# One kernel of a two-block language tower: the routing and linear-attention stages are rearranged on one core

## The edit

- The first stage's sum of embedding rows and output bias into H moves from GpSimd to VectorE.
- The shares of the four picks (`weight`) are no longer worked out in the first route stage, but at the start of VectorE's part of the linear-attention stage (`shares`).
- In both route stages the expert of each block (`expert`, `experti`) is worked out after the one-hot operations instead of before the slots; `chosen`, `ones` and `before` become bfloat16 for the counting matmuls (0 and 1 only).
- The linear-attention stage's first batch is gathered in the order of tiles (its four rows of a tile together), and each of its tiles is added, normalized, transposed and projected by itself.
- The argmax of the second router is taken batch by batch inside the linear-attention stage (`choose`, five VectorE operations on 128x128 elements) instead of over all tiles at the start of the second route stage (six operations, five of them on 128x1024 elements).

```diff
         before = take(P)
-        ones = take(P)
+        ones = take(P, BF16)
+        beforeb = take(P, BF16)
         row_of = take(1)
...
                         ).then_inc(gathered[s * TT + t], 16)
-                    pool.wait_ge(x_ready, pair * 2 + s + 1)
-                    pool.tensor_tensor(H[:, bass.ds((pair * 2 + s) * TT, TT), :], xg[:, s],
-                                       b_o.unsqueeze(1).to_broadcast((P, TT, D)), ALU.add).then_inc(x_kept, 1)
...
+            def keep_rows(b, s):
+                dve.wait_ge(x_ready, b + 1)
+                dve.tensor_tensor(H[:, bass.ds(b * TT, TT), :], xg[:, s], b_o.unsqueeze(1).to_broadcast((P, TT, D)), ALU.add).then_inc(x_kept, 1)
...
                     add_positions(b + 1, 1 - s)
+                keep_rows(b, s)
                 for m in range(4):
...
                 self.rank = te()
-                self.chosen = te()
+                self.chosen = take(NT * E, BF16).rearrange("p (t e) -> p t e", e=E)
                 self.place = te()
...
                 self.start = take(E)
+                self.first = take(E)
                 self.slot = take(NT * K).rearrange("p (t k) -> p t k", k=K)
...
                 link(dve.tensor_tensor(self.start, self.start, self.nblk, ALU.subtract))
-                wide = self.wide[:, 0:N * E].rearrange("p (n e) -> p n e", e=E)
-                link(dve.tensor_tensor(wide, self.start.unsqueeze(1).to_broadcast((P, N, E)),
-                                       count[:, 0:N].unsqueeze(2).to_broadcast((P, N, E)), ALU.is_le))
-                link(dve.tensor_reduce(self.expert, wide, AX.X, ALU.add))
-                link(dve.tensor_scalar(self.expert, self.expert, -1.0, None, ALU.add))
-                link(dve.tensor_copy(self.experti, self.expert))
                 link(dve.tensor_tensor(self.run, self.run, self.total, ALU.subtract))
-                link(dve.tensor_scalar(self.start, self.start, float(P), None, ALU.mult))
-                link(dve.tensor_tensor(self.run, self.run, self.start.unsqueeze(2).to_broadcast((P, E, NT)), ALU.add))
+                link(dve.tensor_scalar(self.first, self.start, float(P), None, ALU.mult))
+                link(dve.tensor_tensor(self.run, self.run, self.first.unsqueeze(2).to_broadcast((P, E, NT)), ALU.add))
                 half = 512 // E
...
                                       self.hi[:, tiles, :].unsqueeze(3).to_broadcast((P, G, K, N)), ALU.is_equal).then_inc(self.hot_ready, 1)
+                E = self.E
+                wide = self.wide[:, 0:N * E].rearrange("p (n e) -> p n e", e=E)
+                link(dve.tensor_tensor(wide, self.start.unsqueeze(1).to_broadcast((P, N, E)),
+                                       count[:, 0:N].unsqueeze(2).to_broadcast((P, N, E)), ALU.is_le))
+                link(dve.tensor_reduce(self.expert, wide, AX.X, ALU.add))
+                link(dve.tensor_scalar(self.expert, self.expert, -1.0, None, ALU.add))
+                link(dve.tensor_copy(self.experti, self.expert))
                 dve.wait_ge(self.listed, NT // G)
...
                 for h in range(parts):
-                    pe.matmul(ps[:, self.within + h, :], before, flat[:, h * 512:(h + 1) * 512], start=True, stop=True)
+                    pe.matmul(ps[:, self.within + h, :], beforeb, flat[:, h * 512:(h + 1) * 512], start=True, stop=True)
                 for h in range(parts):
...
         grank = take(NT * GROUPS5).rearrange("p (t g) -> p t g", g=GROUPS5)
-        wsum = take(NT)
         wx5_in = sem("wx5_in")
...
                 if b == 3:
-                    pe.wait_ge(lists_ready, 3)
+                    pe.wait_ge(lists_ready, 4)
                     d5.pe_count(pe, chosen5, 1)
...
             dve.tensor_copy(countb, count).then_inc(lists_ready, 1)
+            dve.tensor_copy(beforeb, before).then_inc(lists_ready, 1)
             dve.wait_ge(scores_ready, 1)
...
-            link(dve.tensor_tensor(sc, d5.logits, d5.chosen, ALU.mult))
-            link(dve.tensor_reduce(wsum, sc, AX.X, ALU.add))
-            link(dve.tensor_scalar(wsum, wsum, 1e-20, None, ALU.add))
-            link(dve.reciprocal(wsum, wsum))
-            link(dve.tensor_tensor(sc, sc, wsum.unsqueeze(2).to_broadcast((P, NT, E5)), ALU.mult))
-            link(dve.tensor_scalar(sc, sc, 2.5, None, ALU.mult))
-            wide = d5.wide[:, 0:NT * E5].rearrange("p (t e) -> p t e", e=E5)
-            for k in range(K5):
-                link(dve.scalar_tensor_tensor(out=wide, in0=d5.rank, scalar=float(k), in1=sc, op0=ALU.is_equal, op1=ALU.mult))
-                link(dve.tensor_reduce(weight[:, :, k], wide, AX.X, ALU.add))
             gated(4)
...
         passed = sem("passed_too")
+        d5.steps, d5.n = sem("moe_shares"), 0
...
+        def fetch_tiles(pool, a):
+            alone(pool)
+            for s in range(TT):
+                for k in range(K5):
+                    pool.indirect_dma_start(out=back[:, a, s, k, :], out_offset=None, in_=y_dram,
+                                            in_offset=bass.IndirectOffsetOnAxis(ap=at8[:, a, s, k:k + 1].bitcast(U32), axis=0)
+                                            ).then_inc(back_in[a][s][k], 16)
...
+        def shares(dve):
+            link = lambda ins: d5.link(dve, ins)
+            share = d5.run.rearrange("p e t -> p (e t)").rearrange("p (t e) -> p t e", e=E5)
+            wide = d5.total.rearrange("p e t -> p (e t)").rearrange("p (t e) -> p t e", e=E5)
+            wsum = d5.hi[:, :, 0]
+            link(dve.tensor_tensor(share, d5.logits, d5.chosen, ALU.mult))
+            link(dve.tensor_reduce(wsum, share, AX.X, ALU.add))
+            link(dve.tensor_scalar(wsum, wsum, 1e-20, None, ALU.add))
+            link(dve.reciprocal(wsum, wsum))
+            link(dve.tensor_tensor(share, share, wsum.unsqueeze(2).to_broadcast((P, NT, E5)), ALU.mult))
+            link(dve.tensor_scalar(share, share, 2.5, None, ALU.mult))
+            for k in range(K5):
+                link(dve.scalar_tensor_tensor(out=wide, in0=d5.rank, scalar=float(k), in1=share, op0=ALU.is_equal, op1=ALU.mult))
+                link(dve.tensor_reduce(weight[:, :, k], wide, AX.X, ALU.add))
...
         b_r10 = take(E10)
+        best, rev = take(NT), take(E10)
+        weighed = take(TT * E10).rearrange("p (t e) -> p t e", e=E10)
+        rev_ready = sem("rev_ready")
+        choice_steps = sem("choice_steps")
+        chosen10 = sem("chosen10")
         f10 = Front("top")
...
         eps_norm, eps_rms = take(1), take(1)
+        head_sums = sem("head_sums")
+        head_rooted = sem("head_rooted")
+        head_inverse = sem("head_inverse")
+        head_z = sem("head_z")
+        head_turned = sem("head_turned")
+        head_kept = sem("head_kept")
         rms_inverted = sem("rms_inverted")
...
                     fetch_rows(pool, 1 - s, 0, K5)
-            for b in range(3):
+            fetch_index(pool, 0, 0)
+            fetch_tiles(pool, 0)
+            for b in range(1, 3):
                 fetch_index(pool, b, b % 2)
...
                 bank = 4 - 2 * (t % 2)
-                if t == 0:
+                if t == 0 and not first:
                     pe.wait_ge(f9.zT_ready, n + 1)
...
                         mm.then_inc(proj_done, 1)
-            f9.pe(pe, 0, 0)
             pe.wait_ge(w9_in, 96)
...
             for t in range(TT):
+                pe.wait_ge(head_z, t + 1)
+                for k in range(KC):
+                    mm = pe.transpose(ps[:, k, t * P:(t + 1) * P], f9.z[:, 0, t, k * P:(k + 1) * P], ident)
+                mm.then_inc(head_turned, 1)
+                pe.wait_ge(head_kept, t + 1)
                 project(0, 0, t, first=True)
+            pe.wait_ge(head_turned, TT)
+            pe.sem_inc(f9.turned, 1)
             pe.wait_ge(bias_steps, BIAS_STEPS)
...
             act.wait_ge(ones9, 4)
-            f9.act_root(act, 0, 0, eps_norm)
-            f9.act(act, 0, 0, lambda: None)
-            keep(0, 0, range(TT), first=True)
+            for t in range(TT):
+                act.wait_ge(head_sums, t * 2 + 2)
+                act.activation(f9.rstd[:, 0, t:t + 1], f9.mv[:, 0, t, 1:2], ACT.Sqrt, bias=eps_norm).then_inc(head_rooted, 1)
+                act.wait_ge(head_turned, t + 1)
+                act.activation(f9.zT[:, 0, :, t * P:(t + 1) * P], ps[:, 0:KC, t * P:(t + 1) * P], ACT.Copy).then_inc(head_kept, 1)
+                if t >= 1:
+                    keep(0, 0, (t - 1,), first=True)
+            keep(0, 0, (TT - 1,), first=True)
+            act.wait_ge(head_kept, TT)
+            act.sem_inc(f9.rooted, 1)
+            act.sem_inc(f9.zT_ready, 1)
             root_mean_squares(0, 0)
...
             dve.sem_inc(added, 2 * K5 * TT)
+            shares(dve)
+            dve.tensor_scalar(rev, count[:, 0:E10], -1.0, float(E10), ALU.mult, ALU.add).then_inc(rev_ready, 1)
+            dve.wait_ge(rev_ready, 1)
...
+            def choose(b):
+                tiles = bass.ds(b * TT, TT)
+                shape = (P, TT, E10)
```

(50 more changed lines are left out.)

## What the kernel has to compute

```python
# embedding: x = emb[tokens] + pos_enc(S, D); later h = layer_norm(x + attn_out)
# MoE 1 (T = 4096 tokens, E = 16, K = 4, 4 groups of which 2 are kept)
scores = sigmoid(x2d @ router_weight.T)
sc = scores + e_bias[None, :]
...
_, tidx = top_k(masked, K)
tw = take_along_axis(scores, tidx, axis=1)
tw = tw / (sum(tw, axis=-1, keepdims=True) + 1e-20)
tw = tw * 2.5
...
return (routed + shared).reshape(orig_shape)     # h = h + this
# linear attention on layernorm(h)
qkv = x @ W_qkv; q, k, v = split(qkv, 3)
q = relu(split_heads(rmsnorm(q, qn_w))); k = relu(split_heads(rmsnorm(k, kn_w)))
kv = einsum('bhnd,bhne->bhde', k, v)
out = einsum('bhnd,bhde->bhne', q, kv) / (einsum('bhnd,bhd->bhn', q, k.sum(axis=2)) + 1e-6)[..., None]
return out @ W_out + b_out                       # h = h + this
# MoE 2 (E = 32, one pick)
logits = x_flat @ router_w.T + router_b
routed_idx = argmax(logits, axis=-1)
```

## The kernel as it stood

| | |
|---|---|
| time, median of 3 (lowest to highest) | 1894.21 us (1893.02 to 1897.15) |
| profiled execution | 1892.55 us, of which span 1890.5 us |
| busy in the span | PE 83%, PEld 51%, DVE 69%, ACT 49%, POOL 29% |
| first route stage | VectorE from 1058.30 us, the experts' first gather at 1194.70 us |
| linear-attention stage | first instruction 1432.40 us, last VectorE operation starts at 1690.91 us |
| second route stage | VectorE from 1691.35 us, table done about 1738.5 us |

### One profiled run, no edit

How to read it: one execution, slowest core, us unless ns; L and a number is a source line. 1 busy time by engine, 2 the same in 40 slices (tenths; PEclk the granted TensorE clock), 3 DMA queues, 4 the chain that set the end, 5 groups by cost and what they waited for, 6 DMA issues and landing times. The chain is left out here.

```text
span 1890.5 us, 27425 instructions
## 1 busy us (share of the span) xinstructions
PE 1575.3 (83%) x7934; PEld 973.4 (51%) x7935; DVE 1297.3 (69%) x2558; ACT 927.1 (49%) x1722; POOL 553.0 (29%) x589
## 2 busy tenths in 40 slices
PE   5859999999997899999976797799992799962980
PEld 3432333333333456666654454699992577751760
DVE  3748888888883158888888598466664688755332
ACT  3644777777775266666653216333330455512430
POOL 5520000000000113333222000566655777001736
PEclk9987999999998999999996798899996899975995
DMA  3532223222211000000001600355564343021685
GB/s 107 173 136 72 62 73 96 92 60 59 61 35 33 1 1 1 23 23 23 23 23 45 244 1 0 104 171 171 166 151 136 100 121 118 23 85 43 189 152 178
DMA packets 103666, 159.47 MB, mean 84 GB/s; under 512 B 17485, under 2 KB 82125, under 8 KB 102861
## 3 DMA queue, kind: packets, MB, share of 16 engines
q1 hardware_dynamic: 83214, 101.96, 15.9%
q0 software_dynamic: 19200, 52.45, 11.5%
q10 hardware_dynamic: 1152, 3.81, 0.6%
HBM read 101.15 MB, written 56.62 MB: 83 GB/s over the span
## 5 line engine op out<-in xcount | busy, mean ns | idle before, releaser
L639 DVE TENSOR_REDUCE arena<-ps 128x1 f32<-128x512 f32 x512 | 323.0, 684 | 56.3 <-PE ps L431 52.9
L589 ACT ACTIVATE arena<-ps 128x512 f32<-128x512 f32 x512 | 291.4, 599 | 95.8 <-PE ps L457 85.4
L1547 POOL DMA_INDIRECT arena<-z_dram,arena x208 | 200.4, 963 | 237.3 <-DVEq L93 136.2
L457 PE MATMUL ps<-arena 99*128 99x512 bf16 x512 | 194.8, 385 | 3.7 <-DMA arena<-arena 3.6
L431 PE MATMUL ps<-arena 96*128 96x512 bf16 x512 | 181.6, 396 | 16.6 <-DMA arena<-split_dram 16.6
L1798 PE MATMUL ps<-arena 128*128 128x128 f32 x1152 | 142.0, 276 | 0.0
L1888 POOL DMA_INDIRECT arena<-y_dram,arena x128 | 126.9, 991 | 44.1 <-issue 37.6
L467 PE MATMUL ps<-arena 128*32 128x512 f32 x1024 | 136.4, 605 | 1.0 <-ACT arena L589 0.5
L1798 PEld LDWEIGHTS ps<-arena 128*128 128x128 f32 x1152 | 136.0, 193 | 0.1
L1006 PE MATMUL ps<-arena 128*128 128x256 f32 x512 | 115.4, 383 | 13.3 <-ACT arena L1105 13.3
L993 PE MATMUL ps<-arena 128*128 128x512 f32 x256 | 117.2, 612 | 9.9 <-ACT arena L1105 6.8
(11 more groups left out here) (262 smaller groups left out, 3094.5 us busy)
## 6 DMA issues: line engine op xcount, KB each, us to landing
y_dram<-arena SPq DMA_DIRECT2D x104, 256.0 KB, 2.2
arena<-split_dram SPq DMA_DIRECT2D x384, 64.0 KB, 2.3
split_dram<-arena SPq DMA_DIRECT2D x8, 1536.0 KB, 5.4
z_dram<-arena SPq DMA_DIRECT2D x16, 512.0 KB, 3.0
zT_dram<-arena SPq DMA_DIRECT2D x8, 512.0 KB
arena<-zT_dram SPq DMA_DIRECT2D x8, 512.0 KB, 7.2
arena<-in_w_gu SPq DMA_DIRECT2D x1, 4096.0 KB, 19.6
out<-arena SPq DMA_DIRECT2D x16, 256.0 KB, 2.4
```

The costliest lines, as they stand in the source:

```text
L457: pe.matmul(ps[:, 3 + i % 3, :], k6[0:QROWS, r, h, kt * P:(kt + 1) * P], q6[0:QROWS, r, h, :], start=True, stop=True).then_inc(s2_done, 1)
L589: act.activation(pT[:, kt % 2, h, :], ps[:, 3 + (g * 16 + c) % 3, :], ACT.Exp).then_inc(exp_done, 1)
L639: dve.tensor_reduce(nmax[:, qt, h:h + 1], ps[:, i % 3, :], AX.X, ALU.max, negate=True).then_inc(max_done, 1)
L1547: pool.indirect_dma_start(out=self.x[:, s, n, :], out_offset=None, in_=self.source, in_offset=bass.IndirectOffsetOnAxis(ap=self.d.tokens[: ...
```

## Measured

Faster: a run takes 1.1% less time than it did.

The changed kernel takes 1874.5 us (1871.8 to 1877.0) where the kernel before takes 1894.1 us beside it: the ratio is 0.9894, with a 95% interval from 0.9875 to 0.9912. The profiled execution took 1875.4 us, of which the span is 1873.5 us, 17.0 us less than before.

The account below looks back on a forecast made before the run. The kernel is a row of stages with barriers, each part counting by what ends its own stage. Minus 15, 3.5 and 2, plus 1, gives about minus 19.5 us: 1875 us, between 1869 and 1882.

Parts of the forecast that it names:

- the second route stage: Stage where VectorE works alone: argmax, counting matmuls and block experts each save 5 us, together minus 15 us.
- three terms of 5: Second route stage: argmax 6.5 us to about 1.3, 6.88 us counting wait to about 1.7, block experts behind one-hot operations.
- The first route stage: TensorE nearly full; it regains its one wait of 2.40 us and about 1.3 us of counts: minus 3.5 us.
- The first stage: Second batch's gather freed from GpSimd's add, minus 3.4 us; added VectorE operations in later batches, plus 1.4; net minus 2.
- The tile-wise first batch: Linear stage gains almost nothing: projecting 12 us sooner only makes TensorE wait; first scaling stands behind the second batch's rows.
- The shares in the linear-attention stage: The 9 us of shares at the stage's head are caught up while the gathers run.
- The loop with `choose`: Linear-attention loop: `choose` needs 1.3 us where VectorE idled 1.13 us; plus 1 us in all.
- The way to the other side: Shares delay linear head 9 us, `choose` and added sums cost full length: plus 27.7 against minus 18.5, 1903 us; slower 0.03.

## Review

### Why the prediction was right, and where its steps were off

The forecast was 1875 us, between 1869 and 1882; the kernel takes 1874.5 us. Its sum was 19.5 us and so is the difference of the medians. That it fits to the tenth is luck: some terms were off, 1.6 us of the profiled difference lie in a stretch that the sum did not contain, and the second expert stage, which it did not contain either, took anything from 105.1 to 112.2 us in executions of the same code.

**The main cause is the second route stage.** VectorE works alone there, so every operation and every wait that leaves it shortens the program. The stage went from 47.7 to 32.9 us, -14.8 us, of the 17.0 us by which the profiled span shrank. The forecast was -15, in three terms of 5: the argmax taken per batch (6.6 us became 1.6), the counting matmuls in bfloat16 (VectorE's wait of 6.88 us became 2.12), and the experts of the blocks moved behind the one-hot operations (5.1 us of work that now fills a wait, 6.19 us before and 1.28 after). With only these three undone and all else kept, the kernel took 1883.9 us, 0.9960 of the kernel before, against 0.9894 with them: about 12.5 us of the gain go with them. That is less than 14.8 us, since in that kernel the second half of the counting matmuls ran at the higher clock (1.88 us for four, 3.15 in the kernel before), which cut VectorE's wait from 6.88 to 5.49 us, and the linear-attention loop without the argmax was 1.0 us shorter. The three parts were undone together; the share of each is read from the timelines.

**The first route stage** was forecast at -3.5 us, as a stage in which TensorE is nearly full and gets back only its one wait of 2.40 us and 1.3 us of counting. It measured -3.3, from 136.4 to 133.1 us: the wait of 2.40 us is gone, and the counting matmuls hold TensorE for 0.9 us instead of 1.7, so that they gave back 0.9 us and not 1.3. That 9 us of shares had left VectorE there was rightly given no term: with the shares put back into it the stage still takes 133.1 us. So VectorE is not what holds this stage up, apart from the one wait.

**The first stage** was forecast at -2 us: -3.4 for the second batch's gather, which no longer waits behind GpSimd's addition, and +1.4 for the sums that VectorE now makes in seven later batches. It gave 3.1 us up to the first attention matmul. The first term held: the sum of the third batch's rows and positions starts at 34.7 us instead of 38.0, 3.3 us sooner. In the second the forecast set 1.2 us of added work against a stall of 1.4 us that goes away, which would be -0.2 us in a batch, and counted +0.2. The trace sides with what it counted, and not with its two numbers: a batch took 13.1 us instead of 13.0 on average over the next four, and the lead shrank from 3.3 to 2.7 us; behind the eighth batch another 0.8 us went. These 1.3 us are the forecast's 1.4. What it lacked is a wait of 1.28 us for the eighth batch's rows, which is gone in the kernel after and gave 1.1 us back. VectorE's added operation takes 1.2 us in each batch, and its operation beside GpSimd's sum, 2.08 to 2.11 us before, takes 0.69 now; why their sum is not a gain was not followed up. With the sum alone back on GpSimd, both the 2.06 us and the waits for embedding rows (17.6 us in all, 16.5 before and 8.7 after) came back, and the first attention matmul started 5.9 us later than in a kernel run beside it with the sum on VectorE. Part of these 5.9 us is not explained. The kernel's time, 0.9889 (0.9856 to 0.9923) of the kernel before, could not show 3 us either way. The Trainium skill, SBUF — State Buffer, section "SBUF: two separate sides", states that a VectorE operation with two inputs in on-chip memory and a GpSimd operation that reads it exclude each other for their whole length. The trace agrees: 2.06 us instead of 0.69 beside a GpSimd sum of 2.55 us.

**The tile-wise first batch** was forecast to give nothing, and it gives nothing. With it undone, the kernel took 1872.0 us, 0.9897 of the kernel before, and the first projection moved from 16.0 to 32.9 us after the stage's start while the first scaling of q and k stayed at 47.5 to 47.8. (The projection starts 16.3 us sooner than before the change, 32.3 to 16.0, where the forecast said 12.) The forecast's reason was that the scaling stands behind the second batch's rows in VectorE's order. It does, but this is not the whole of it. With the scaling put ahead of those rows, it ran 14.5 us sooner, the part behind it grew by 14.4 us, and the kernel took 1871.2 us, 0.9886 (0.9869 to 0.9902). The second batch's scaling then started 73.0 us into the stage, and in the kernel after 73.35 us. So the order alone is not what holds the stage up. In that kernel VectorE waited 2.9 us for the third batch's rows, as it waits for the second's in the kernel after; GpSimd sends one gather in each 1.25 us. But one gather there took 4.05 us to prepare and set all those behind it back by 3.1 us, and in the kernel after VectorE waits for none of the third batch's rows. So whether the pace of the gathers alone would have taken the whole gain stays open; up to some 3 us of the earlier order can't be excluded.

**The shares in the linear-attention stage** were said to be caught up while the gathers run. Nearly so: the head of the stage grew by 0.8 us, from 47.0 to 47.8, and with the shares back in the route stage it was 46.7. The growth comes by way of the gathers: the index copy ahead of the first of them took GpSimd 0.63 us beside the shares and 0.21 without them, and the second batch's last row was added 45.1 us into the stage instead of 44.2 before. Head and loop together differ by 0.2 us (259.2 and 259.0). The time did not show it (1870.8 us, 0.9886 of the kernel before, with the shares moved back).

**The loop with `choose`** (the argmax of one batch) was forecast at +1 us: 1.3 us in each step against 1.13 us of idle time. The size held and the place did not. In the full steps it cost nothing: from one batch's logits to the next took 24.9 us before, after, and with the argmax taken out of the loop again. VectorE idled three times in such a step, 1.13, 0.39 and 0.75 us, 2.3 us in all, and `choose` took about 1.5 us of them. It cost its length once, at the end: from the last but one logits to the last it took 16.81 us, and 15.55 in both kernels without it, because there its operations stand ahead of the last batch's statistics, which start 6.0 us behind the last but one logits instead of 4.7, and all up to the last logits waits for them. With the argmax out of it the loop took 210.4 us instead of 211.4. Between before and after the loop's length is the same, 211.5 and 211.4 us, since its first two steps took 1.6 us less after the change (25.6 and 24.9 us instead of 26.1 and 25.9); the cause of that was not looked for. An added operation is to be set against all idle time between two hand-overs, not against the longest wait, and the last step is to be counted by itself.

**What the sum did not contain** is the second expert stage. Its code was not touched, and it took 105.4 us before and 110.0 after in the profiled executions, and 105.1 to 112.2 us in five further kernels that leave it as it is. Its first 68 us are alike to about 1 us (the 54th gather goes out 68.1 to 69.2 us into the stage); the rest of the scatter lies in the last blocks. That is why the two profiled spans differ by 17.0 us, though the kernel after is 21.8 us ahead when the second table is done. It is not a cost of the change as far as the runs show: with only the tile-wise first batch or only the shares undone the stage took 105.7 and 106.9 us. With the gathers of the padding blocks (the blocks at the end of the list that hold no tokens and all ask for one row) spread over 128 different rows, the stage took 98.7 us and the kernel 0.9803 of the kernel before.

The way to the other side, 1903 us, needed the shares to delay the head in full and the added operations to cost their own length in each batch. None of the three came true: the shares cost the head 0.8 us, because VectorE waits there for gathers anyway; the batch-wise argmax cost 1.3 us once instead of seven times; and the added sums cost about 0.15 us in each batch.

### What to carry to other kernels

Count a change to a program of stages by what ends each stage. Work taken from an engine that works alone counts in full (14.8 us of the 15 expected), work taken from or put on an engine that waits for another counts next to nothing (9 us of shares: at most 1.1 us), and starting a chain sooner brings nothing if the next operation still stands behind another batch's rows (17 us of earlier projection: nothing). Before an order of operations is blamed for a wait, look one batch further for what else would hold it. Look at the first and the last step of a loop by themselves: what is free in the full steps can cost its whole length in the last (1.3 us here). Where two executions of the same code differ in one stage, look for transfers whose addresses are all the same.

### What the runs showed of the hardware

- Gathers of 128 rows by indirect DMA landed after a median of 11.3 us when all 128 indices were the same row, and after 3.1 us when they were 128 different rows; the plain stores beside them took 4.7 and 2.3 us. The second expert stage took 98.7 us with different rows, and 105.1 to 112.2 us in the kernels with the same row. That the equal addresses are the cause is shown by this one change of the data; which part of the memory path serializes them is not.
- The preparation of a gather on GpSimd took 4.05 us instead of 0.95 while VectorE made eleven additions of 128x256 float32 in a row (4.43 us). Beside eight such additions in a row, in the kernel after, it took up to 1.28 us. The Trainium skill, SBUF — State Buffer, section "SBUF: two separate sides", states that GpSimd can't write the descriptors of its transfers while VectorE runs an operation in a 2-port performance mode; for a VectorE operation with two inputs in on-chip memory, as these additions are, it states a conflict with a GpSimd operation that reads that memory. Whether the 4.05 us come from such a conflict no run here tells.
- The four calls that count the second mixture's experts appear in the trace as eight matmuls of 128x512 in float32 and as four in bfloat16. The eight took 6.7 us (kernel before, granted clock 0.50 to 0.60 of the full one) and the four 1.9 us (kernel after, 0.50).
- With the second route stage undone, the first four of the eight float32 matmuls took 3.59 us at a granted clock of 0.52 and the second four 1.88 us at 1.00, the higher of its two levels. In the kernel before the second four took 3.15 us at 0.60, and VectorE waited 6.88 us for all eight instead of 5.49. TensorE had been idle for 6.88 us ahead of them in the one kernel, and for 7.09 us in the other.
